# Local attention stacks: the PSUM bank and the place in the order of the feed-forward's third chunk

### What does this kernel compute?

```python
h = shift_token(x)                       # second half of the channels from the token before
q, k, v = split(h @ wqkv)                # heads of 64 channels
q, k = l2norm(q) * qs, l2norm(k) * ksc
q, k = rotary_xpos(q, k)
x = x + local_attention(q, k, v) @ wo    # own window and the one before
h = shift_token(x)
h = (h - mean(h)) / sqrt(var(h) + 1e-5) * lg + lb
a, g = split(h @ w1 + b1)                # 341 channels each
x = x + (a * gelu(g)) @ w2 + b2
```

### Which lines change?

The third chunk of the feed-forward's first product is written to bank 0, where the first chunk was, and no longer to bank 7. Its wait (`free[bank]`) is therefore for VectorE's product of the first chunk, `hu_ready` of chunk 0. On TensorE it is issued after the transposes of unit 0's probabilities and no longer ahead of unit 1's scores. The second product (`down`) writes to bank 1, no longer to bank 0. The order on the other engines stays as it is: ScalarE runs all three gates ahead of `copy_pT(i, 0)`, and VectorE all three products after `subtract(i, 1)`. Both stacks use this code.

```diff
-    B_HID, B_DOWN = (B_QKV[0], B_QKV[1], B_T), B_QKV[0]
+    B_HID, B_DOWN = (B_QKV[0], B_QKV[1], B_QKV[0]), B_QKV[1]
...
                     hidden(i - 1, 0)
                     hidden(i - 1, 1)
-                    hidden(i - 1, 2)
                     scores(i, 1)
                     turn_p(i, 0)
+                    hidden(i - 1, 2)
                     values(i, 0)
                     turn_qk(i, 2, "q")
```

### What did one profiled run look like?

The page is one execution under the profiler, slowest core; times in us unless marked ns, Lnnn a source line. Parts: engine busy times, 40 slices in busy tenths (PEclk is TensorE's granted clock), DMA queues, the critical chain, the costliest instruction groups (busy, mean ns, idle before and its releaser), DMA issues. The chain is left out here.

```text
span 1111.7 us, 25015 instructions; the slowest of 8 cores (1099.6 to 1111.7 us)
## 1 busy us (share of the span) xinstructions
PE 926.8 (83%) x7471; PEld 641.4 (58%) x7471; DVE 695.2 (63%) x1606; ACT 539.4 (49%) x1039; POOL 545.2 (49%) x499
## 2 busy tenths in 40 slices
PE   4999668898898988989889897687777788777898
PEld 3666435665565665655656555545664555556576
DVE  4755367878888788778887775283445555542333
ACT  0333155566666766667666673332214554542311
POOL 5000097976978779778797693113115435511000
PEclk9999787899999989999899998888667778988799
DMA  6300030325315214412431130160411102100000
GB/s 182 101 6 9 6 61 15 70 40 133 73 25 147 41 35 104 104 36 47 125 72 40 35 66 9 48 183 1 118 52 31 23 15 35 20 16 1 1 1 10
DMA packets 139205, 59.31 MB, mean 53 GB/s; under 512 B 122913, under 2 KB 135714, under 8 KB 137922
## 3 DMA queue, kind: packets, MB, share of 16 engines
q1 hardware_dynamic: 139074, 57.71, 22.6%
HBM read 29.90 MB, written 0.52 MB: 27 GB/s over the span
## 5 line engine op out<-in xcount | busy, mean ns | idle before, releaser
L455 POOL TENSOR_TENSOR lo_t<-lo_qc,lo_table 128x256 f32<-128x256 f32 x192 | 176.1, 938 | 113.3 <-ACT lo_qc L763 48.0
L438 POOL TENSOR_TENSOR lo_rn<-lo_ssq,lo_power 128x8 f32<-128x8 f32 x96 | 183.8, 1918 | 0.0
L926 PE MATMUL bank<-lo_wqkv,lo_hT 128*128 128x512 f32 x288 | 145.9, 611 | 5.4 <-ACT lo_hT L741 2.5
L572 DVE TENSOR_TENSOR lo_qr<-lo_t,lo_rn 128x512 f32<-128x512 f32 x96 | 96.2, 1002 | 42.7 <-POOL lo_rn L438 34.3
L943 PE MATMUL bank<-ident_sb,lo_qr 128*128 128x128 f32 x384 | 70.2, 313 | 35.0 <-DVE lo_hu L656 24.3
L943 PEld LDWEIGHTS bank<-ident_sb,lo_qr 128*128 128x128 f32 x384 | 48.3, 159 | 74.0 <-issue 73.6
L119 POOL MEMSET n_power<- 128x2 f32 x8 | 0.8, 101 | 181.0 <-POOLq L1226 101.2
L763 ACT ACTIVATE lo_qc<-bank 128x512 f32<-128x512 f32 x96 | 56.1, 598 | 42.1 <-PE bank L926 41.6
L551 DVE TENSOR_TENSOR lo_t<-lo_qc,lo_table 128x512 f32<-128x512 f32 x96 | 69.3, 722 | 8.9 <-ACT lo_qc L763 5.6
L790 ACT ACTIVATE lo_kbd<-bank 64x512 f32<-64x512 f32 x96 | 56.7, 591 | 31.9 <-PE bank L943 30.6
L65 PE MATMUL bank<-ident_sb 128*128 128x128 f32 x334 | 53.3, 328 | 15.7 <-PEq L2707 9.0
(11 more groups left out here) (344 smaller groups left out, 2044.4 us busy)
## 6 DMA issues: line engine op xcount, KB each, us to landing
lo_vw<-lo_vtok SPq DMA_DIRECT2D x180, 128.0 KB, 3.4
lo_wqkv<-in_lo_Wqkv_dram SPq DMA_DIRECT2D x6, 1536.0 KB, 8.0
rf_W<-in_rf_W_dram SPq DMA_DIRECT2D x2, 2048.0 KB, 13.3
lt_vw<-lt_vtok SPq DMA_DIRECT2D x28, 128.0 KB, 3.0
lo_wo<-in_lo_Wo_dram SPq DMA_DIRECT2D x6, 512.0 KB, 8.6
lo_w<-in_lo_W_dram SPq DMA_DIRECT2D x6, 341.0 KB, 4.1
lt_wqkv<-in_lt_Wqkv_dram SPq DMA_DIRECT2D x2, 768.0 KB, 7.6
lo_w<-in_lo_W_dram SPq DMA_DIRECT2D x6, 192.0 KB, 4.2
```

The costliest lines, as they stand in the source:

```text
L438: pool.tensor_tensor(out=rn[:, n % 4, :], in0=ssq[:, n % 4, :], in1=power[:], op=ALU.pow)\
L455: last = pool.tensor_tensor(out=dst[:, :, o:o + 32], in0=src[:, :, s:s + 32], in1=table[:, i // SEQ % 2, u // 2, row, o:o + 32].unsqueeze( ...
L572: dve.tensor_tensor(out=fresh(qr[:, n % 4, :], HD), in0=fresh(t1[:, n % TB, :], HD), in1=rn[:, n % 4, :].unsqueeze(2).to_broadcast([P, 8, ...
L926: pe.matmul(psum[bank][:], hT[:, i % 2, t * P:(t + 1) * P], wqkv[:, i // SEQ % 2, col:col + CW], start=True, stop=True).then_inc(qkv_ready ...
```

### How fast was the old version?

| | |
|---|---|
| median of the runs | 1108.35 us |
| profiled execution, slowest core (core 4) | 1111.7 us |
| spans of the eight cores in it | 1099.6 to 1111.7 us |
| TensorE matmuls busy | 926.8 us (83%) |
| VectorE busy | 695.2 us (63%) |
| ScalarE busy | 539.4 us (49%) |
| GpSimd busy | 545.2 us (49%) |
| stretch 360 to 500 us, inside the first stack: TensorE, VectorE, ScalarE, GpSimd busy | 124.1, 109.9, 94.8, 107.0 us of 140 |
| granted TensorE clock in that stretch, and in 790 to 1000 us | 0.95 and 0.80 of full speed |

### What was predicted before the run?

TensorE was taken to bound the local stacks; 23 us (first stack), 4 us (second stack) and 3 us (last sequences) gave 30 us over 1108.35, so 1138 us, range 1124 to 1149 us.

### What happened to the run time?

The edit cost 4.2% of the run time.

The changed kernel is slower: the ratio to the kernel before is 1.0422, with a 95% interval of 1.0389 to 1.0454, which on 1108.4 us is about 47 us more.

What follows compares the result with a forecast made beforehand.

Steps and rivals of the forecast that it cites:

- the old wait: First stack: TensorE waits eleven times before the transposes of unit 2's q, 24.3 us in all; the change removes this.
- the new chain: First stack: VectorE's first product, third chunk, gate, copy of pT, values; transposes of unit 2's q start 2.4 us later.
- 2.1 us per step persist: First stack: of each 2.4 us delay 2.1 us stay in the time, 11 x 2.1 = 23 us.
- hardly any slack: First stack: TensorE has hardly any slack behind the transposes of unit 2's q, so 2.1 us of each delay persist.
- The second stack: 4 us forecast: Second stack: 3 sequences cost about 1.3 us each, 4 us.
- The earlier scores: Second stack: unit 1's scores come about 0.8 us earlier, where VectorE was waiting for them.
- The last steps: 1.4 us each forecast: Last sequence of each stack: nothing to overlap, so the round trip adds about 1.4 us twice, 3 us.
- The other side: VectorE's first product moves up, up to 24.3 us of waits vanish, about 1084 us; chance 0.03 for faster by over 1%.

### Why was the prediction right about the direction and wrong about the size?

Forecast were 1138 us, with a range of 1124 to 1149 us, and 90% for slower. The kernel is slower, by a ratio of 1.0422 (1.0389 to 1.0454), about 1155 us, and outside the range.

**Main cause.** The third chunk of the feed-forward's first product needs bank 0, and that is free only after VectorE's product of the first chunk, which stands late in VectorE's order. TensorE waits for it 4.0 us in each step of the first stack (48.4 us in 12), and behind it hang the third gate, the copy of pT and the values. With the third chunk in bank 7 again, and only its late place kept, the kernel took 0.9987 of the time before (0.9958 to 1.0017). With the new banks and the new order kept, and only VectorE's first product moved ahead, it took 0.998 (0.9946 to 1.0014). The loss is therefore neither in the late place nor in the sharing of banks 0 and 1 as such, but in the time at which that one product comes. It has two parts: the longer chain, and a TensorE clock that falls to 1.2 GHz behind the wait.

**That the old wait goes and the new chain costs more: right.** The 24.3 us of waits ahead of unit 2's q are gone. Counted from the first chunk's start, the forecast had the third chunk end at 9.1 us, the values start at 10.6 us and the transposes of unit 2's q start at 11.5 us. The changed kernel has 9.2, 10.5 and 12.4 us in its mildest step and 10.1, 11.4 and 13.3 us in its usual one. With the wait filled by useless matmuls, the steps in which the clock held have 9.2, 10.5 and 11.5 us, so the order and the lengths of the chain were right for a TensorE at full clock. With the copy of pT and the values taken out of the chain, in front of the third gate and chunk, the ratio fell to 1.0157 (1.006 to 1.0253). By the middle values, six tenths of the loss hang on what stands behind the wait; the interval allows four to nine tenths.

**That 2.1 us per step persist, 23 us in the first stack: this is the step that failed.** The stack grew by 36.3 us, 3.3 us per step, and two terms were wrong.

The first is the clock, which had no term at all. The forecast took the third chunk and the values at their price before the change. They now stand behind 4.2 us in which TensorE did nothing; the granted clock of the 8.9 us that follow is 0.61 to 0.63 in the step looked at, for most of it the lower level of 1.2 GHz. The values took 1.96 us and not 1.09 us, and in ten of eleven steps the third chunk took 1.62 to 1.98 us and not 1.07 us. So the transposes came 4.1 us later in the mean, and not 2.4 us.

The second is the share that persists. The forecast gave TensorE hardly any slack behind the transposes, and let 2.1 of 2.4 us through. In the changed kernel with the wait filled, 36 of 80 steps (eight cores, the last step of each left out) kept the clock: their transposes came 2.5 us later than before, but the steps grew by only 1.1 us (0.9 to 1.4). In the other 44 some half clock was left, and they grew by 2.3 us.

The two errors have opposite signs. At 1.1 us a step the eleven steps would cost about 12 us without any loss of clock, half of the 23 us forecast, and about 24 of the 36.3 us are the clock's; this is an estimate from these rows. That the first stack with the wait filled was 22.8 us longer than before on core 5, 2.1 us per step and so just the forecast, is luck: it is a mixture of the two kinds of step. Over the whole kernel the filling brought the ratio from 1.0422 to 1.0231, 20 of the 46 us by the stages, which is a lower bound for the clock's share, as some half clock was left.

**Why the slack was not seen.** The kernel before had a stretch at 0.65 behind its own wait as well. Filling that wait raised the granted clock from 0.96 to 1.00 in the stretch from 360 to 500 us and changed nothing in the time: 0.9993 (0.9959 to 1.0026). TensorE's wait for VectorE's rotated q and k grew instead, from 5.2 us in 7 to 17.4 us in 12, 1.4 us each. So VectorE leaves TensorE some 1.4 us per step behind this point, and in the kernel before the half clock used it up, which made it look as if there were no slack. A delay of 2.5 us less 1.4 us of slack gives the 1.1 us of the steps with the clock held.

**The second stack: 4 us forecast, 10.0 us measured.** The earlier scores did come: VectorE's row maximum had 1.64 us of idle time before it and not 3.38 us. But the stack took 119.9 to 120.5 us on cores 4 to 7 of the changed kernel, where the kernel before took 108.5 to 110.3 us on seven cores and 113.9 us on one. The last step also lost its clock for another stretch: output projections of the same shape took 2.04 us where they had taken 1.13 us, and from 1028 to 1040 us the granted clock was 0.50. With the waits filled, the stack was 3.5 us longer than before on core 5, close to the forecast, but it took 113.3 to 118.3 us over the eight cores, so this closeness is luck too. Why the clock fell in the last step of the one kernel and not of the other was not tried by itself, and how the 10 us divide stays open.

**The last steps: 1.4 us each forecast.** In the second stack it is 4.64 us before and 5.98 us after from the first chunk to the second product, 1.34 us more.

**The other side**, that the product would move up by itself and the wait vanish, did not come about. Only a changed order on VectorE did that. It gave back the loss, but over the whole kernel none of the 24.3 us: where the clock held, a step of the first stack was 1.1 us shorter than before (36 of 80 steps), and where it did not, 0.4 us longer.

### What carries over to other kernels?

Before a PSUM bank is reused within one pass, look at where the engine that empties it has that work in its own order, and at what stands behind the waiting instruction on the third engine: here a gate held up a copy, and the copy the matmuls. A wait that TensorE is given must be priced twice, by its length and by the work that may follow it at 1.2 GHz. Whether that second part counts depends on whether another engine is the later one behind it, and filling the wait with useless matmuls in both kernels shows just that. The same test shows slack that a low clock hides: a kernel that seems to have none at 1.2 GHz can have some at 2.4 GHz. Where steps of one kernel differ in their clock, read them apart, because a single step or the mean can match a forecast by luck.

### What did the runs show of the hardware?

- In the kernel before, the clock fell behind a wait of 2.29 us, which itself stood behind 0.94 us of idle time and 1.09 us of work (granted clock of 0.65 in the 4.6 us that follow). With 8 useless matmuls in that wait (16 instructions in the trace, 2.05 us) the granted clock of the stretch from 360 to 500 us was 1.00. The Trainium skill, page "TensorE: Matmul & The Clock Gate", section "Part 1: The HAM clock gate", says that the throttled state is the default and that activity releases it; these rows agree.
- The same waits do not always lead to the same clock. With VectorE's first product moved ahead, TensorE waits 1.66 to 1.77 us and then, after 1.07 us of work, 1.30 us in nine of eleven steps. Behind these waits the values took 1.09 us in six steps and 1.96 us in three. In the two others the first wait was 2.05 and 2.10 us, and the values took 1.96 us. With 3.29 us of filling ahead, waits of 1.0 to 1.4 and 1.30 us left the values at 1.09 us in four steps and at 1.66 to 1.96 us in the other seven. The length of the last wait alone does not tell whether the clock falls.
- In the last step of the second stack the same sequence of sparse work was followed by different clocks. The first table is of the changed kernel, the second of the kernel before:

```profile
1020.00:1024.00 4.00, 1.98 (x25) 1.52 (x26) 1.67 (x6) 1.71 (x3) 0.00 (x0) 1.00 0.00 0
1024.00:1028.00 4.00, 2.58 (x22) 1.52 (x22) 0.83 (x4) 1.15 (x3) 0.00 (x0) 0.55 0.02 4
1028.00:1032.00 4.00, 3.31 (x14) 3.07 (x15) 0.29 (x1) 0.00 (x0) 0.00 (x0) 0.50 0.00 0
```

```profile
986.00:990.00 4.00, 1.90 (x24) 1.41 (x24) 2.17 (x7) 1.92 (x5) 0.00 (x0) 1.00 0.00 0
990.00:994.00 4.00, 2.01 (x23) 1.35 (x24) 0.83 (x4) 1.31 (x4) 0.00 (x0) 1.00 0.02 4
994.00:998.00 4.00, 2.81 (x22) 2.48 (x21) 0.58 (x2) 0.00 (x0) 0.00 (x0) 1.00 0.00 0
```

  TensorE was busy about half of the time in both. After 1024 us the changed kernel had 0.55 and then 0.50, and the output projection took 2.04 us; the kernel before kept 1.00, and it took 1.13 us.
